# Experts stage: SiLU before copy on ScalarE, gates before result sum on VectorE, expert table in parts

## The diff under test

On ScalarE the SiLU of group g comes ahead of the copy of g-1. On VectorE the gates of g come ahead of the sum of g-2. The table of the other 304 pages is made in four parts of 76 pages, at the end of turns 3 to 6, and TensorE waits for it at the end of turn 7. At the start TensorE does 16 warm-up matmuls, the first p_x, and 8 more, where it did 50 ahead of that p_x. TensorE's order is otherwise the same.

```diff
@@ -1547,6 +1547,8 @@
         SLOTS = 8
         FIRST = J * SLOTS
         SEEN = STEP_T + 2
+        REST_AT, REST_PARTS = 3, 4
+        REST = (PAGES - FIRST) // REST_PARTS
         rows = sb("x_rows", [P, SLOTS, J, ROW], U32)
         xt = sb("xt", [P, 2, J, P], FP16)
         page_codes = sb("page_codes", [1, PAGES, SEEN], U32)
@@ -1612,13 +1614,17 @@
                                                                     min_val=0, max_val=E_N - 1, skip_runtime_bounds_check_because="chosen by a table of expert numbers")[1]
 
                 loaded = {}
-                warm_up(40)
+                warm_up(16)
 
                 def body(g, u, i, nxt, cur, prev, old):
                     v = u % 2
                     un, i_n = (u + 1) % SLOTS, i + 1 if u == SLOTS - 1 else i
                     if nxt and not cur:
-                        warm_up(10)
+                        pe.wait_ge(rows_in[un], 16 * (i_n + 1))
+                        for j in range(J):
+                            last = nc.tensor.transpose(p_xt[:, P * j:P * j + P], rows[:, un, j, ROW_X:ROW_X + C].bitcast(FP16), ident16)
+                        last.then_inc(s["x_turned"], 1)
+                        warm_up(8)
                         pe.wait_ge(s["top_first"], 1)
                     if cur and u == 0:
                         loaded[0] = experts_of(0, i)
@@ -1630,9 +1636,9 @@
                                 last = mm(p_h[v][:, 2 * P * je:2 * P * je + 2 * P], xt[:, v, je // 2, :],
                                           n.w12[:, bass.ds(e, 1), part, :, :].rearrange("p o w h -> p (o w h)"), start=(part == 0), stop=(part == 1))
                         last.then_inc(s["h_ready"], 1)
-                    if nxt:
+                    if nxt and cur:
                         pe.wait_ge(rows_in[un], 16 * (i_n + 1))
-                        wait(pe, s["x_copied"], g + 1)
+                        pe.wait_ge(s["x_copied"], g + 1)
                         for j in range(J):
                             last = nc.tensor.transpose(p_xt[:, P * j:P * j + P], rows[:, un, j, ROW_X:ROW_X + C].bitcast(FP16), ident16)
                         last.then_inc(s["x_turned"], 1)
@@ -1644,17 +1650,17 @@
                         last.then_inc(s["t_ready"], 1)
                     if nxt and cur and u < SLOTS - 1:
                         loaded[u + 1] = experts_of(u + 1, i)
-                    if isinstance(g, int) and g == SLOTS - 1:
-                        pe.wait_ge(s["top_rest"], 1)
                     if old:
-                        before = loaded[u - 2] if u >= 2 else experts_of((u - 2) % SLOTS, i - 1)
+                        chosen_e = loaded[u - 2] if u >= 2 else experts_of((u - 2) % SLOTS, i - 1)
                         pe.wait_ge(s["t_copied"], g - 1)
                         wait(pe, s["y_done"], g - 2)
-                        for je, e in enumerate(before):
+                        for je, e in enumerate(chosen_e):
                             last = mm(p_y[:, P * (je // 2):P * (je // 2) + P], hid_t[:, v, je, :],
                                       n.w[:, bass.ds(e * C + W_AT["w3"][0], C)].unsqueeze(1).broadcast_to([P, 2, C]),
                                       start=(je % 2 == 0), stop=(je % 2 == 1))
                         last.then_inc(s["y_ready"], 1)
+                    if isinstance(g, int) and g == SLOTS - 1:
+                        pe.wait_ge(s["top_rest"], REST_PARTS)
 
                 run(pe, body)
 
@@ -1664,14 +1670,14 @@
 
                 def body(g, u, i, nxt, cur, prev, old):
                     v = u % 2
+                    if cur:
+                        act.wait_ge(s["h_ready"], g + 1)
+                        wait(act, s["hid_done"], g - 1)
+                        A(act1[:, v, :, :], by_expert(p_h[v])[:, :, 0, :], ACT.Silu, scale=1.0 / (X_SCALE * W_SCALE)).then_inc(s["silu_done"], 1)
                     if prev:
                         act.wait_ge(s["t_ready"], g)
                         wait(act, s["y_ready"], g - 2)
                         A(hid_t[:, 1 - v, :, :], p_ht[1 - v][:, :].rearrange("p (je t) -> p je t", t=P), ACT.Copy).then_inc(s["t_copied"], 1)
-                    if cur:
-                        act.wait_ge(s["h_ready"], g + 1)
-                        wait(act, s["hid_done"], g - 1)
-                        A(act1[:, v, :, :], by_expert(p_h[v])[:, :, 0, :], ACT.Silu, scale=1.0 / (X_SCALE * W_SCALE)).then_inc(s["silu_done"], 1)
 
                 run(act, body)
 
@@ -1679,10 +1685,10 @@
             def _(dve):
                 V = nc.vector
 
-                def table(part, loaded_sem, top_sem):
+                def table(part, loaded_sem, top_sem, before=0):
                     dve.wait_ge(loaded_sem, 16)
                     V.tensor_reduce(code_top[:, part], page_codes[:, part, :], X, ALU.max).then_inc(top_sem[0], 1)
-                    dve.wait_ge(top_sem[0], 1)
+                    dve.wait_ge(top_sem[0], before + 1)
                     V.tensor_scalar(chosen[:, part, 0], code_top[:, part], E_N - 1, None, ALU.bitwise_and)
                     V.tensor_scalar(chosen[:, part, 1], code_top[:, part], 4, None, ALU.logical_shift_right).then_inc(top_sem[1], 1)
 
@@ -1694,13 +1700,6 @@
                         dve.wait_ge(s["x_turned"], g + 2)
                         wait(dve, s["h_ready"], g)
                         V.tensor_copy(xt[:, 1 - v, :, :].rearrange("p j t -> p (j t)"), p_xt).then_inc(s["x_copied"], 1)
-                    if nxt and not cur:
-                        table(slice(FIRST, PAGES), s["codes_rest"], (s["max_rest"], s["top_rest"]))
-                    if old:
-                        uo = (u - 2) % SLOTS
-                        dve.wait_ge(s["y_ready"], g - 1)
-                        V.tensor_tensor(y[:, uo, :, :], p_y[:, 0:J * P].rearrange("p (j k c) -> p j k c", j=J, k=2)[:, :, 0, :],
-                                        rows[:, uo, :, 0:C].bitcast(FP32), ALU.add).then_inc(s["y_done"], 1)
                     if cur:
                         dve.wait_ge(s["silu_done"], g + 1)
                         wait(dve, s["t_ready"], g - 1)
@@ -1709,6 +1708,14 @@
                             last = V.scalar_tensor_tensor(hid[:, v, je, :], by_expert(p_h[v])[:, je, 1, :], rows[:, u, je // 2, at:at + 1].bitcast(FP32),
                                                           act1[:, v, je, :], ALU.mult, ALU.mult)
                         last.then_inc(s["hid_done"], 1)
+                    if old:
+                        uo = (u - 2) % SLOTS
+                        dve.wait_ge(s["y_ready"], g - 1)
+                        V.tensor_tensor(y[:, uo, :, :], p_y[:, 0:J * P].rearrange("p (j k c) -> p j k c", j=J, k=2)[:, :, 0, :],
+                                        rows[:, uo, :, 0:C].bitcast(FP32), ALU.add).then_inc(s["y_done"], 1)
+                    if isinstance(g, int) and REST_AT <= g < REST_AT + REST_PARTS:
+                        k = g - REST_AT
+                        table(slice(FIRST + REST * k, FIRST + REST * (k + 1)), s["codes_rest"], (s["max_rest"], s["top_rest"]), k)
 
                 run(dve, body)
 
```

## The program it belongs to

```python
logits = jnp.einsum('bsd,de->bse', x, gate_w) + gate_b
probs = jax.nn.softmax(logits, axis=-1)
top_probs, top_idx = jax.lax.top_k(probs, 2)
top_probs = top_probs / jnp.sum(top_probs, axis=-1, keepdims=True)
...
h1 = jnp.einsum('bsd,edh->bseh', x, w1)
h2 = jnp.einsum('bsd,edh->bseh', x, w2)
hidden = jax.nn.silu(h1) * h2
expert_out = jnp.einsum('bseh,eho->bseo', hidden, w3)
return jnp.einsum('bseo,bse->bso', expert_out, dispatch)
```

## Where the time went without the edit

| what | before |
| --- | --- |
| time, median of 3 (lowest to highest) | 2243.88 us (2235.66 to 2244.47) |
| time of the profiled execution | 2236.95 us |
| its span | 2235.2 us |
| experts stage in it, from the first warm-up matmul | 1661.0 to 2235.2 us |
| TensorE busy from 1850 to 1950 us | 82.24 of 100 us, granted clock 1.00 |
| VectorE, ScalarE, GpSimd busy there | 44.99, 32.56, 58.13 us |
| TensorE idle ahead of p_y (line 1654), whole stage | 30.9 us, of which "issue" 23.2 us |

### Profiler output for the unedited kernel

The page is one execution under the profiler, slowest core; times in us unless marked ns, Lnnn a source line. Parts: engine busy times, 40 slices in busy tenths (PEclk is TensorE's granted clock), DMA queues, the critical chain, the costliest instruction groups (busy, mean ns, idle before and its releaser), DMA issues. The chain is left out here.

```text
span 2235.2 us, 42987 instructions
## 1 busy us (share of the span) xinstructions
PE 1885.0 (84%) x11012; PEld 1147.9 (51%) x11013; DVE 1644.2 (74%) x4901; ACT 1267.0 (57%) x2317; POOL 1192.3 (53%) x1420
## 2 busy tenths in 40 slices
PE   4888689999999999999678888888627888888886
PEld 2555533333333333333256676666526666666665
DVE  5999869999999999999637777777614444444443
ACT  3888757676777777767456666666402333333332
POOL 0000066767676767676204666666644555555555
PEclk9888789999999999999889999999759999999999
DMA  8655312222222222222000000000121222222211
GB/s 188 136 131 127 117 38 77 93 75 94 75 94 75 94 75 94 75 94 75 0 1 15 28 28 29 28 28 27 33 45 42 52 50 51 55 56 55 54 46 23
DMA packets 122220, 143.80 MB, mean 64 GB/s; under 512 B 16974, under 2 KB 103873, under 8 KB 113808
## 3 DMA queue, kind: packets, MB, share of 16 engines
q1 hardware_dynamic: 105744, 123.37, 20.2%
q0 software_dynamic: 16384, 19.37, 2.7%
HBM read 101.73 MB, written 45.09 MB: 66 GB/s over the span
## 5 line engine op out<-in xcount | busy, mean ns | idle before, releaser
L1724 POOL DMA_INDIRECT out_h<-y,x_rows x320 | 314.4, 983 | 262.2 <-DVE y L1702 199.5
L1670 ACT ACTIVATE hid_t<-p_ht 128x512 f32<-128x512 f32 x160 | 95.5, 597 | 380.2 <-PE p_ht L1643 380.2
L982 POOL TENSOR_TENSOR tree<-xs 128x1024 f32<-128x1024 f32 x64 | 164.7, 2573 | 253.1 <-POOLq L79 253.1
L815 PE MATMUL p_kv<-xs,wv 128*128 128x512 f32 x512 | 262.6, 595 | 0.0
L1702 DVE TENSOR_TENSOR y<-p_y,x_rows 128x128 f32<-128x128 f32 x160 | 46.7, 292 | 291.7 <-PE p_y L1654 291.7
L779 PE MATMUL p_kv<-xs,wk 128*128 128x512 f32 x512 | 233.0, 598 | 0.0
L1479 POOL DMA_INDIRECT pages<-rows,place_i x192 | 194.7, 1014 | 67.8 <-issue 67.2
L1654 PE MATMUL p_y<-w,hid_t 128*128 x1280 | 182.7, 284 | 30.9 <-issue 23.2
L854 ACT ACTIVATE w_wide<-p_w 128x512 f32<-128x512 f32 x256 | 152.2, 595 | 70.8 <-PE p_w L801 62.1
L1654 PEld LDWEIGHTS p_y<-w,hid_t 128*128 128x128 f32 x1280 | 155.0, 190 | 62.9 <-issue 62.8
L1630 PE MATMUL p_h<-w,xt 128*128 x1280 | 170.4, 275 | 15.8 <-DVE xt L1696 10.3
(11 more groups left out here) (285 smaller groups left out, 4533.6 us busy)
## 6 DMA issues: line engine op xcount, KB each, us to landing
xs<-in_x SPq DMA_DIRECT2D x64, 1024.0 KB, 5.0
pages<-pad SPq DMA_DIRECT2D x16, 1320.0 KB, 9.3
x_rows<-pages SPq DMA_DIRECT2D x160, 132.0 KB, 2.2
out_h<-y,x_rows POOLq DMA_INDIRECT x320, 2.2
ids<-in_ids SPq DMA_DIRECT2D x16, 256.0 KB, 5.2
pos<-in_pos SPq DMA_DIRECT2D x16, 256.0 KB, 3.4
pages<-rows,place_i POOLq DMA_INDIRECT x192, 2.3
raw<-in_w SPq DMA_DIRECT2D x4, 512.0 KB, 11.9
```

Of the source, the lines that this page charges most:

```text
L815: mm(p_kv[(c + 1) % 3][:, :], n.wv[:, :], window_order(xs[:, uv, px[c]]), start=True, stop=True).then_inc(s["v_ready"], 1)
L982: G.tensor_tensor(tree1[:, :].rearrange("p (y rowx) -> p y rowx", y=8), xs[:, un, :].rearrange("p (y h rowx) -> p y h rowx", h=2, rowx=128 ...
L1724: nc.gpsimd.indirect_dma_start(out=out_rows, out_offset=bass.IndirectOffsetOnAxis(ap=rows[:, uo, j, ROW_NO:ROW_NO + 1], axis=0), in_=y[:, ...
```

## Timing with the edit

The edit saved 4.6% of the run time.

The changed kernel takes 2134.95 us (median of 4 runs, 2132.32 to 2142.44), against 2240.63 us before (median of 4, 2235.66 to 2244.47): ratio 0.9535, 95% interval 0.9501 to 0.9569.

What follows compares the result with a forecast made beforehand. TensorE was taken to set the pace in the experts stage, held once a turn by p_ht's wait for hid. 2244 - 62 (that wait) - 12 (the start) = 2170 us, range 2156 to 2192.

Steps and rivals of the forecast that it cites:

- What set the turn: Experts stage: TensorE sets the pace, held once a turn as p_ht waits 0.43 us for hid in 3.31 us.
- What the wait was worth: Experts stage: p_ht's wait goes in full, the turn becomes 3.31 - 0.43 = 2.88 us, 62 us less over the stage.
- The room for the gates: Experts stage: SiLU and gates end near 1908.7, TensorE asks for hid near 1910.3, so about 1.5 us are spare.
- GpSimd "at 58%": By the profile's table, GpSimd at 58% busy, like VectorE at 45%, has room for the change.
- The start: Start of the experts stage: table in four parts hidden in VectorE's idle time, shorter warm-up and the clock, together 12 us.
- "Issue" ahead of p_y: Ahead of p_y: the 23.2 us of issue stay, as the reads of the expert numbers stay where they are.
- The clock as a way to slower: TensorE nearly always busy, granted clock falls from 1.00; 60 half-clock turns give back 138 us, near 2308 us; slower 0.02.

## Looking back

### Why the prediction fell short

**What set the turn: right, but for the copy.** It was said that TensorE sets the pace and is held once a turn, since the gates stand behind a sum that waits for p_y and the SiLU behind a copy. The hold by the sum is the one that counted: in the trace of before the SiLU is over at 1905.87, the gates start at 1906.23, behind the sum. The main cause of the outcome is that this wait is gone: 0.43 us of visible idle time ahead of p_ht in a turn of 3.31 us before, none in a turn of 2.65 us after. With only the start changed the kernel took 2227.6 us; with both orders as well, 2135.0 us. The clock has no share in it: from 1700 to 2100 us it is 1.00 with and without the orders. So the two orders brought 92.7 of the 106 us.

**Both orders are needed: the prediction left that open.** With the gates first but the SiLU still behind the copy the kernel took 2178.7 us, so the gates' place alone brought 49 us. With the SiLU first but the gates still behind the sum it took 2223.5 us, 4 us from the 2227.6 us of the start alone (the runs of the two overlap, from 2220 to 2229 and from 2222 to 2230 us), with the same turn of 3.3 us. On top of the gates' place the SiLU's brought another 44 us. Two holds stood on the gates, and the later one, the sum, hid the other.

**What the wait was worth: this is the step that failed.** The prediction took the turn after as 3.31 - 0.43 = 2.88 us "of TensorE's own work", and 62 us for the stage. The turn came out at 2.65 us and the steady part at 91 us less. The idle time ahead of a matmul is counted from the modelled end of the matmuls before it, but matmuls that need not wait start before that end. The trace of before has a held turn and, at the start of a pass, one that nothing holds:

```profile
1868.93 0.27 PE L1637 MATMUL p_x<-h,x_rows 128*128 128x128 f16 x2
1869.05 0.65 PE L1643 MATMUL p_ht<-f,hid 128*128 128x128 f32 x4
...
1903.38 0.28 PE L1637 MATMUL p_x<-h,x_rows 128*128 128x128 f16 x2
1904.09 0.42 PEld L1643 LDWEIGHTS p_ht<-f,hid 128*128 128x128 f32 x4 [0.61 <-DVE hid L1709]
1904.09 0.66 PE L1643 MATMUL p_ht<-f,hid 128*128 128x128 f32 x4 [0.43 <-DVE hid L1709]
...
1904.83 1.15 PE L1654 MATMUL p_y<-w,hid_t 128*128 x8
```

Held, p_ht starts 0.71 us after p_x; not held, 0.12 us. After the change it starts 0.17 us inside p_x (1904.13 against 1904.02 + 0.28), and p_y follows p_ht's start by 0.67 us instead of 0.74. So 0.43 + 0.17 + 0.07 is the measured 0.66 us, within rounding. The trace of before had the better number on another row, that of the weight load of p_ht, with about 0.60 us of idle time a turn:

```profile
L1643 PEld LDWEIGHTS p_ht<-f,hid 128*128 128x128 f32 x640 | 67.5, 141 | 86.9 <-DVE hid L1709 86.4 <-issue 0.3
```

These 86.4 us are 141 waits. The visible 61.7 us of the matmul row were also 141 waits, and 141 x 0.66 is 93 us. When VectorE was loaded with the gates three times, so that the turn rose to 3.50 us, the same gap between the visible wait (0.60 us) and the turn's growth (0.85 us) came back; with the copy put back ahead of the SiLU the turn was 0.34 us longer and the visible wait 0.12 us. So the forecast priced the wait by its visible idle time alone and left out the overlap that it takes from the matmuls around it, 0.23 us a turn. The Trainium skill, in "Perfetto Trace Analysis", section "Tensor Engine Instruction (MATMUL, LD_WEIGHTS)", says that the profiler estimates the end of a TensorE instruction instead of observing it; the starts of p_x and p_ht in the changed kernel, 0.11 us apart where p_x is put down for 0.28 us, fit that.

**The room for the gates: half of the forecast, and enough.** About 1.5 us were to be spare between the end of the gates and TensorE's call for them; the trace shows 0.74. The call was put at 1910.3 us, which is 1907.40 + 2.88 and so still has one wait of 0.43 us in it that the forecast itself took away; the rest is the shorter turn and the earlier start of p_ht. GpSimd "at 58%" had room, but little: two scatters a turn need 2.58 us when they are backed up, of a turn of 2.65.

**The start: right in size.** 12 us were forecast; with the start alone changed the gain was 12.4 us (by the interval 8 to 17), in the changed kernel's trace 12.9 us. The table is made in VectorE's idle time but for its first part: it holds TensorE for 0.53 us of visible idle time, and the turn around it takes 3.67 us from p_y to p_y where its neighbours take 2.47 and 2.52. The second p_h takes 1.19 us instead of 1.89. Before, it came behind 9.84 us of idle time, at a granted clock of 0.50 (1675 to 1685 us), the lower of the two levels; after, the clock is 1.00 from 1666 us on. No run separates the parted table from the shorter warm-up.

**"Issue" ahead of p_y: right.** 23.2 us before, 22.0 us after. Gaps of about 0.6 us stand ahead of two p_y in a pass of eight turns, in both traces. The turn around the start of a pass is the same too, 3.92 and 3.93 us from p_y to p_y, so seven turns of eight got shorter: 27.31 - 22.78 = 4.53 us a pass, against 7 x 0.66.

**The clock as a way to slower: did not come.** From 1850 to 1950 us TensorE is busy 91.44 us where it was 82.24, and the granted clock is 1.00 in both.

### What to carry to other kernels

The price of a wait on TensorE is read from the starts of its instructions, or from the idle time of the weight load behind the wait, not from the idle time of the matmul: here 0.66, 0.60 and 0.43 us. A turn of the same trace in which nothing holds the matmul shows what the starts look like without the wait. When an engine's instruction stands behind two other pieces of work, find both and compute the turn with each taken away alone; the one that ends first is worth nothing until the other has gone. Put first on a side engine what the pace-setting engine will ask for next, and the rest behind it.

### What the runs showed of the hardware

A wait of TensorE can all but vanish from the matmul row and still cost: with the copy ahead of the SiLU the turn was 0.34 us longer, the matmul row had 0.12 us of idle time, the weight-load row 0.29 us.

The weight loads of p_ht start 0.05 us after the first of the two p_x matmuls (1904.07 against 1904.02) when nothing holds them.

GpSimd is now close behind TensorE. Two scatters a turn start 1.29 us apart when it is backed up, 2.58 us a turn, against TensorE's 2.65. Near the end of the changed kernel it is in fact behind:

```profile
2112.93 0.98 POOL L1731 DMA_INDIRECT out_h<-y,x_rows  x1 [0.30 <-issue]
2114.22 0.98 POOL L1731 DMA_INDIRECT out_h<-y,x_rows  x1 [0.30 <-issue]
2115.51 0.98 POOL L1731 DMA_INDIRECT out_h<-y,x_rows  x1 [0.30 <-issue]
```

That fits the 1.7 us by which the stretch behind the last p_y grew. In a steady turn this leaves 0.07 us. Over a pass of eight turns it leaves more, since TensorE takes 22.78 us and 16 scatters 20.6 us, and GpSimd is seen idle around the start of a pass (1.51 us ahead of the scatter at 1873.12). By this estimate a further gain on TensorE's side would run into GpSimd after some 2.1 us a pass, or 0.27 us a turn; no run tried it.
